# Loading int32 weights with a converting GpSimd DMA instead of a SyncE DMA and a VectorE cast

### What does this kernel compute?

```python
# x: (4, 8192, 1024); 16 heads of 64
q = elu(x @ Wq.T) + 1; k = elu(x @ Wk.T) + 1; v = x @ Wv.T
kv_sum, k_sum = running sums over the sequence of outer(k, v) and k   # per head
attn = (q . kv_sum) / (q . k_sum + 1e-8)
x = layernorm(x + attn @ Wo.T)
# FFN, with int32 weights in 0..255 and one scale per 128 rows and column
w1 = (fc1_q - 128.0) * fc1_scales      # 1024 x 4096
w2 = (fc2_q - 128.0) * fc2_scales      # 4096 x 1024
h  = layernorm(x) * gamma + beta
x  = layernorm(x + x + 0.5 * (silu(h @ w1 + b1) @ w2 + b2))
```

### What does the change do?

The raw tiles and the casts go. The int32 rows are read by DMAs that GpSimd issues, straight into the f32 tiles, so that the DMA converts; SyncE keeps the scales and the stores.

```diff
-        g1raw = G("g1raw", [128, F], I32)
-        g2raw_a = G("g2raw_a", [128, D], I32)
-        g2raw_b = G("g2raw_b", [128, D], I32)
...
             if c % 4 == 0:
                 gr, gn = (g1a, "g1a") if gq % 2 == 0 else (g1b, "g1b")
-                op("sync", lambda e, gq=gq: e.dma_start(
-                    out=g1raw[:], in_=fc1q_h.ap()[128 * gq:128 * gq + 128, :]),
-                   dma=True, writes=["g1raw"])
-                for sl8 in range(8):
-                    op("vector", lambda e, sl8=sl8, gr=gr: e.tensor_copy(
-                        out=gr[:, 512 * sl8:512 * sl8 + 512], in_=g1raw[:, 512 * sl8:512 * sl8 + 512]),
-                       reads=["g1raw"], writes=[gn])
+                op("gpsimd", lambda e, gr=gr, gq=gq: e.dma_start(
+                    out=gr[:], in_=fc1q_h.ap()[128 * gq:128 * gq + 128, :]),
+                   dma=True, writes=[gn])
                 op("sync", lambda e, gq=gq: e.dma_start(out=s1b[:], in_=fc1sb_h.ap()[gq, :, :]),
                    dma=True, writes=["s1b"])
             g2r, g2n = (g2a, "g2a") if c % 2 == 0 else (g2b, "g2b")
-            g2w, g2wn = (g2raw_a, "g2raw_a") if c % 2 == 0 else (g2raw_b, "g2raw_b")
-            op("sync", lambda e, g2w=g2w, c=c: e.dma_start(
-                out=g2w[:], in_=fc2q_h.ap()[128 * c:128 * c + 128, :]),
-               dma=True, writes=[g2wn])
-            for sl2 in range(2):
-                op("vector", lambda e, sl2=sl2, g2r=g2r, g2w=g2w: e.tensor_copy(
-                    out=g2r[:, 512 * sl2:512 * sl2 + 512], in_=g2w[:, 512 * sl2:512 * sl2 + 512]),
-                   reads=[g2wn], writes=[g2n])
+            op("gpsimd", lambda e, g2r=g2r, c=c: e.dma_start(
+                out=g2r[:], in_=fc2q_h.ap()[128 * c:128 * c + 128, :]),
+               dma=True, writes=[g2n])
             op("sync", lambda e, c=c: e.dma_start(out=s2b[:], in_=fc2sb_h.ap()[c, :, :]),
                dma=True, writes=["s2b"])
```

### What does the profiler show before the change?

One profiled execution on the slowest core, in us unless ns is written; L12 is line 12 of the kernel. 1 busy time (PEld: TensorE's weight loads), 2 busy tenths in 40 slices (PEclk: granted clock), 3 DMA queues, 4 the chain that ended last, 5 costly groups with the idle time before them and its releaser, 6 DMA issues.

```text
span 3563.8 us, 32001 instructions; the slowest of 8 cores (3541.7 to 3563.8 us)
## 1 busy us (share of the span) xinstructions
PE 2213.4 (62%) x11268; PEld 981.9 (28%) x11268; DVE 1315.0 (37%) x1980; ACT 875.8 (25%) x1162; POOL 43.6 (1%) x86
## 2 busy tenths in 40 slices
PE   1565665555566846674677467757766775577375
PEld 0222222222232323232333233323322332233132
DVE  1444444434333244233423342333332334223414
ACT  0111111122332133213321431142124222321321
POOL 1000000000000000000000000000000000000000
PEclk9777767677678967896779677968896988798698
DMA  8444444420002321122112211222122222230142
GB/s 163 133 137 144 148 137 143 130 56 7 6 16 52 84 74 27 48 77 74 30 48 74 74 30 50 72 74 62 39 58 66 74 51 69 63 90 24 47 119 71
DMA packets 171888, 262.20 MB, mean 74 GB/s; under 512 B 40659, under 2 KB 114387, under 8 KB 169684
## 3 DMA queue, kind: packets, MB, share of 16 engines
q1 hardware_dynamic: 159924, 234.93, 22.6%
q0 software_dynamic: 11808, 25.24, 4.8%
HBM read 251.82 MB, written 33.55 MB: 80 GB/s over the span
## 4 chain that ended last, share of the span: by engine, by line
PE 47%; DVE 19%; DMA 11%; ACT 11%; issue 8%; another core or an unknown queue 2%; SPq 1%; DVEq 1%; ACTq 0%
PE PS L531 13%; PE PS L513 13%; PE PS L326 7%; PE PS L690 5%; DMA g2raw_a<-fc2q 4%; PE PS L790 4%; DVE z_sb L544 3%; ACT h_fm L471 2%; DMA w1d<-wsl_a 2%; DVE st_m L762 2%; DMA g2raw_b<-fc2q 2%; DMA out<-out_s 2%; DMA w1d<-wsl_b 2%; DVE v_tm L346 1%
## 5 line engine op out<-in xcount | busy, mean ns | idle before, releaser
L531 PE MATMUL PS<-w2r_a,y_fm 128*128 128x512 bf16 x1024 | 293.9, 424 | 190.6 <-DVE z_sb L544 91.8
L326 PE MATMUL PS<-wqkv,x_fma 128*128 128x512 bf16 x1536 | 380.5, 406 | 8.6 <-DVE ksr_f L380 4.0
L690 PE MATMUL PS<-wqkv,x_fma 128*128 128x512 bf16 x512 | 180.1, 529 | 295.7 <-ACT x_fma L298 295.7
L544 DVE TENSOR_TENSOR z_sb<-PS,z_sb 128x512 f32<-128x512 f32 x192 | 132.7, 691 | 525.8 <-PE PS L531 515.8
L519 ACT ACTIVATE y_fm<-PS,b_s 128x512 bf16<-128x512 f32 x256 | 176.4, 689 | 511.2 <-PE PS L513 493.3
L513 PE MATMUL PS<-h_fm,w1r_a 128*128 128x512 bf16 x1024 | 260.3, 416 | 57.3 <-ACT y_fm L519 35.0
L531 PE MATMUL PS<-w2r_b,y_fm 128*128 128x512 bf16 x1024 | 258.6, 398 | 0.0
L513 PE MATMUL PS<-h_fm,w1r_b 128*128 128x512 bf16 x1024 | 233.8, 388 | 4.9 <-DVE st_m L762 3.0
L326 PEld LDWEIGHTS PS<-wqkv,x_fma 128*128 128x128 bf16 x1536 | 156.4, 103 | 233.4 <-issue 76.9
L334 ACT ACTIVATE t<-PS 128x1024 bf16<-128x1024 f32 x64 | 65.6, 1025 | 604.2 <-PE PS L326 497.4
L531 PEld LDWEIGHTS PS<-w2r_a,y_fm 128*128 128x128 bf16 x1024 | 100.7, 105 | 369.5 <-issue 302.9
(11 more groups left out here) (141 smaller groups left out, 2484.3 us busy)
## 6 DMA issues: line engine op xcount, KB each, us to landing
w2r_a<-w2d SPq DMA_DIRECT2D x32, 1024.0 KB, 5.6
w2r_b<-w2d SPq DMA_DIRECT2D x32, 1024.0 KB, 7.4
g1raw<-fc1q SPq DMA_DIRECT2D x8, 2048.0 KB, 8.9
s1b<-fc1sb SPq DMA_DIRECT2D x8, 2048.0 KB, 13.4
s2b<-fc2sb SPq DMA_DIRECT2D x32, 512.0 KB, 5.0
out<-out_s SPq DMA_DIRECT2D x32, 512.0 KB, 2.7
g2raw_a<-fc2q SPq DMA_DIRECT2D x16, 512.0 KB, 9.2
g2raw_b<-fc2q SPq DMA_DIRECT2D x16, 512.0 KB, 4.0
```

The costliest lines, as they stand in the source:

```text
L326: op("tensor", lambda e, d=d, s=s, xfm=xfm: e.matmul(PS[g][:, 512 * s:512 * s + 512], xfm[:, 128 * d:128 * d + 128], wqkv[:, 3072 * d + D ...
L531: op("tensor", lambda e, m=m, s=s, rbuf=rbuf: e.matmul(PS0[:, 1024 + 512 * s:1536 + 512 * s], y_fm[:, 512 * (m % 8) + 128 * t: 512 * (m % ...
L544: op("vector", lambda e, t=t, s=s: e.tensor_tensor(out=z_sb[:, D * t + 512 * s:D * t + 512 * s + 512], in0=PS0[:, 1024 + 512 * s:1536 + 51 ...
L690: op("tensor", lambda e, d=d, s=s: e.matmul(PS1[:, 512 * s:512 * s + 512], x_fma[:, 128 * d:128 * d + 128], wqkv[:, 3072 * d + 512 * s: 30 ...
```

### How long did it take before?

| | |
|---|---|
| time, median of 3 (lowest to highest) | 3575.09 us (3564.89 to 3710.75) |
| profiled execution | 3565.34 us, span 3563.8 us on core 3 |
| busy: PE, DVE, ACT, POOL | 62%, 37%, 25%, 1% |
| cores' spans, granted clocks | 3541.7 to 3563.8 us, 0.792 to 0.801 |
| 90 to 680 us: DMA share of each stretch | 0.47 to 0.52 |
| 90 to 680 us: granted clock of each stretch | 0.69 to 0.73 |

### What happened to the run time?

The kernel now needs 4.6% less time.

The kernel after takes 3432.62 us (median of 9 runs, 3392.62 to 3572.82) against 3588.29 us before (10 runs); the ratio is 0.9542, 95% interval 0.9486 to 0.9598. The core span, the mean over a die's four cores and the median over the dies, fell from 3553.3 to 3384.2 us, by 169.1.

What follows compares the result with a forecast made beforehand. VectorE's program order was taken to bound the prefix loop, shutting TensorE out. Four chunks fall from 78.9 to 57 us, 22 us eight times, about 175; 3565 less 175 gives 3390 us, 3335 to 3460 in 8 of 10 cases.

Steps and rivals of the forecast that it cites:

- The sum: Prefix loop: 22 us saved per four chunks, eight times, about 175 us; later stages have none of the changed work.
- A group of four chunks: Prefix loop: four chunks at 13.5 us plus 3 us, 57 us against 78.9 before.
- four chunks at 13.5 us: Prefix: the v_tm copy can start 3.3 us earlier, so an ordinary chunk of about 17 us becomes about 13.5.
- 3 us more for the wait for s1b: Long chunk of each four: some 3 us extra, because 2 MB of s1b are still fetched at its start.
- the early loads would collide with the stores: VectorE's list in the prefix: its stores share the DMA engines with loads that now come early; no size given.
- TensorE's block of 30 matmuls: Prefix chunk: the matmul block stays as it was, as do the copy, state and ksr steps.
- the 14.38 us of one fc2q load: Prefix before, long chunk: taken as one fc2q wait of 14.38 us, queued behind the fc1q and s1b loads.
- the 78.9 us for four chunks: Prefix before: the same VectorE copy stands at 303.60 and, four chunks later, at 382.52 us.
- The next limit: Prefix: VectorE's own list, end of casts to khat's end, takes 11.7 us, close to the new chunk of about 13.5.
- The rival: Prefix: software queue at 147 GB/s, 228 us instead of 115; slower conversion ends near 3600 us. Chances: within 2% 0.05, slower 0.03.

### Why was the prediction right?

**The main cause is a wait in the wrong place; the casts' work is the smaller part.** The changed work lies in the first loop, the prefix, 32 chunks of 128 tokens. Before, VectorE began each chunk by waiting for an int32 tile and casting it, ahead of the copies that empty TensorE's transposes, so that TensorE stood still behind it. Those waits came to 185 us on core 4 (fc2q 113.9, fc1q 71.2). TensorE's waits for these copies fell from 235.9 to 72.4 us with the change, and the prefix's end moved from a mean of 711.2 to 547.5 us, by 164; on core 4 it moved by 171.1 us and the end of the core's work by 170.8, so nothing was gained later. With the raw loads merely issued by GpSimd and every cast kept, the kernel took 0.9604 of the time before, against 0.9542 with the change. With every load and cast kept, and the casts only moved in VectorE's list to behind the copy of V out of PSUM (v_tm), it took 0.9640. So 116 us can be had without touching a byte of work. With the loads already early, taking the casts away is worth 28 us more by the prefix ends and 34 by the core spans (the mean over a die's four cores, the median over the dies), about a fifth of the whole.

**The sum was right: forecast 175 us, measured 164 by the mean prefix end and 169 by the core spans.** The time forecast, 3390 us, stands at the low end of the nine measured (3392.62; median 3432.62), inside the range of 3335 to 3460. Some 8 of the 164 us come before the loop's first v_tm copy (mean 91.5 us before, 83.6 after): with fc1q alone moved to GpSimd's queue it already stood at a mean of 85.5 us. I had not counted that.

**A group of four chunks: forecast 57 us, measured 57.8 on core 4, in part by luck.** I had four chunks at 13.5 us and, in the group, 3 us more for the wait for s1b, the 2 MB of scales fetched once per group. Two stretches came out as forecast, at 13.3 and 13.8 us. The wait for s1b was 3.0 us each time (20.9 us in seven), but the stretch that holds it was only 1.3 us longer than 13.5. The stretch in which the early 2 MB fc1q load runs took 15.9 us, 2.4 more than 13.5: that the early loads would collide with the stores that VectorE waits for I had named without a price, and 58.7 us of waiting for the first of these stores became 102.1. With six of the eight fc1q loads left out, the core span was 27 us shorter. Too much in one place and nothing in another cancelled.

Two more steps were not as I had them. TensorE's block of 30 matmuls, which I kept at 9 us, took 7.5 to 7.7 us in the mean on the four cores of the kernel after at a granted clock of 0.84, and 8.4 to 8.7 us on the four at 0.74 to 0.76 (before: 7.9 to 8.5 us). It mattered little: where the blocks were some 0.9 us longer, the group of four took 58.7 us against 57.4, not 3.6 us more, since VectorE's list with its waits for stores was on the path as often as the block (in the chain from 230 to 345 us on core 4 the block has 24%, the two waits for w1 stores 25%). And I took the 14.38 us of one fc2q load for a wait. That is its time from issue to landing; in it VectorE waited 9.14 us for fc1q, cast for 4.14 and waited 2.07 us for fc2q. The sum didn't rest on it: the 78.9 us for four chunks were read from VectorE's own copies.

**The next limit was close, as said.** VectorE's own list, from the end of the casts to the end of the chunk's last step, with two round trips to DRAM in it, was put at 11.7 us a chunk, just under the new cycle. Two more slice tiles, which take those round trips off it, made the core span another 25 us shorter (ratio 0.9458). What was missing is that the scales of w2 (s2b) stood next: 79 us of waits appeared there.

**The rival failed in its price.** I let the software queue, which does the converting loads, run at 147 GB/s because it had written 25.24 MB in 4.8% of 16 engines' span. After, it wrote 58.79 MB in 7.5%: the added 33.55 MB took 4145 engine-us (7.5% of 16 times 3453.8 us) less 2737 before (4.8% of 16 times 3563.8), that is 1408, which is 381 GB/s over 16 engines. A factor of two in the low figure is the counting: the 25.24 MB are written bytes of loads that turn f32 into bf16 and so read twice as much, 295 GB/s by bytes read. The rest, to 381, no run here explains; the added packets were larger, 5.8 KB against 2.1 written. The conversion itself cost the queue nothing visible: with the same loads issued by GpSimd unconverted, it was busy for 7.8% of a span of 3430.2 us, against 7.5% of 3453.8 with the conversion. The x loads took a median of 5.9 and 6.4 us on core 4 against 3.9 before, and TensorE there never waited for one after the first.

### What carries over to other kernels?

Where an in-order engine serves another one, look at what it waits for ahead of the step that the other needs, and move or prefetch that; here the size of the work there mattered less than its place. Gains of parts don't add where one wait hides the next: taking away 71 us of waits gave 22 us, because the following load stood behind the same queue. A load moved early should be checked against small stores on the critical path that share the DMA engines with it. And a row of the chain that names a load is the load's flight, not the wait of the engine behind it: the engine's own rows have the wait.

### What did the runs show of the hardware?

- A 128 KB store took 2.0 us in the median (the second w1 slice of a chunk, before and after), and about 7 us (issued 291.47, done 298.5) behind a 2 MB load issued at 287.71 and two 512 KB loads issued at 284.93 and 286.23, though SyncE had issued the store and GpSimd the 2 MB load. The Trainium skill ("DMA: Bandwidth & Descriptors", section "Issuing engines are not separate DMA queues") says that transfers of all issuing engines run on the same 16 DMA engines and interleave; the trace agrees. The same section of the Trainium skill says that issuing from several engines saves only the issue time. Here issuing from GpSimd moved the prefix's end by 135 us with the same bytes and the same casts: GpSimd's list has no store of VectorE's slices in front of the load, so it issued one load 28 us ahead of its cast.
- An int32 to f32 conversion in a GpSimd-issued load cost that queue no visible time: 7.5% of a span of 3453.8 us with it, 7.8% of 3430.2 without, for the same 58.79 MB. The hardware queue's 279 GB/s over 16 engines (201.38 MB in 20.9% of the span) against 381 for the added loads is no clean comparison, for its packets were smaller, 1.3 KB in the mean against 5.8.
- The same 30 matmuls of 128x512 took 8.98, 8.29, 7.71 and 6.63 us at granted clocks of 0.73, 0.80, 0.85 and 1.00. The two slower blocks came behind pauses of TensorE of 4.1 us (0.73) and 15.1 us (0.80), the two faster ones behind pauses of under 2 us, but these four make no rule: the order within each pair doesn't follow the length of the pause, in the kernel after on core 4 a block of 8.92 us (start 233.80) also came behind pauses of under 1 us, and why a block of one chunk runs at 1.00 and that of the next at 0.85 is open. The block that starts at 365.36 is followed by the next transposes at 371.83, 215.7 ns for each matmul, the level of 2.4 GHz. The Trainium skill ("TensorE: Matmul & The Clock Gate", section "Wait — 56ns, not 53.3ns?") gives 426.7 ns from start to start for 512 columns at 1.2 GHz and 215.7 ns at 2.4 GHz; the trace agrees for the faster level.
